# Attention stage: index copies on POOL, seven operations fewer on VectorE, constant products ahead of two waits of TensorE

## The chip, the cores and the metric

The kernel runs on one core of one Trainium2 chip. The metric is the device time of one execution, in microseconds. The core's engines are TensorE (PE, with its weight loads as PEld), VectorE (DVE), ScalarE (ACT), GpSimd (POOL) and SyncE (SP). They run side by side and are ordered by semaphores alone.

## What is computed

The reference runs four graph layers one after the other, with a layer norm after each; 6250 nodes with 160 numbers (64 scalars, 32 vectors of 3), 206250 edges. The change lies in the second, an attention layer. Cut to what matters:

```python
msg_s = (s_n @ Ws_src)[src] + (s_n @ Ws_dst)[dst]        # gathered rows, one per edge
msg_v = ...[src] + ...[dst]
w1 = rbf @ W_rbf
m1_s, m1_v = _cg_tp(msg_s, msg_v, y0, y1, w1...)
a = (m1_s @ W_alpha).reshape(e, H, AS_)
a = jnp.where(a > 0, a, 0.2 * a)
a = jnp.sum(a * alpha_dot, axis=-1, keepdims=True)       # one logit per head
ex = jnp.exp(a - amax[dst])
alpha = ex / (den[dst] + 1e-16)
val_s = m1_s @ Ws_val
val_v = jnp.einsum('ecx,cd->edx', m1_v, Wv_val) * jax.nn.sigmoid(val_s @ Wg)[..., None]
val_s = jax.nn.sigmoid(val_s)
m2_s, m2_v = _cg_tp(val_s, val_v, y0, y1, w2...)
h = ...(m2_s @ Ws_vlin, m2_v with Wv_vlin)
agg = jax.ops.segment_sum(alpha * h, dst, num_segments=n)
```

## The kernel before

The edges are padded to 1620 tiles of 128, one edge per partition. The stage in question is `edge_layer1`, which handles one tile per step. Its softmax is a running one: for each node a row of 328 numbers (`COMB`) in a table in HBM holds the node's projected features (160), the running maximum of 4 heads, and 4 x 41 accumulators. There are six such tables (`SLOTS`), and tile t works on table t mod 6. A tile reads the rows of its edges' nodes (gather to `crow`), updates them and writes them back (scatter, semaphore `written`), so a table may be read again, six tiles later, only when the write has landed.

All engines run the same software pipeline: `run_steps` makes one pass for the first six tiles, then a hardware loop whose body holds six steps (270 turns in all), so all engines pass a branch and fill some registers once in six steps (lines 98 and 99). In step s each engine works on several tiles: a = s - 2, b = s - 3, c = s - 4, and POOL on s and s - 5. The order on each engine is the order in which the code is written:

- SP loads keys, radial features (`rbf`) and edge geometry (`yt`) of a tile.
- POOL gathers `srow` (L1001) and `crow` (L1008) of tile s by the index columns `take`, which DVE has copied out, and scatters `crow` of tile s - 5 (L1015) by the column `put`.
- DVE copies the indices (L1198, L1199, L1207), adds the gathered rows (`mv`, L1203, L1204), forms the products of the first tensor product for a (`qs`, `qv`, `by_y1`, `pairs`, `m1`: L1213 to L1232), the sigmoid's affine part for b (`sg`, L1226), the gated values (`vv`, L1237), the leaky ReLU (`lr`, L1240), the products for b (`by_y2`, L1174), the maximum over the tile for c (`mx`, L1248), the logits (`lw`, L1251, summed in L1278 to `lg`), dot and cross products (L1183, L1184), the new maximum and the two differences (L1256 to L1262), the scaling of the row (L1266), the weighted heads (`hw`, L1270), the two masks of equal keys (L1275, L1276), the copy of the maximum into the row (L1281), and the row's last sum with PSUM's `ps_g` (L1284, semaphore `row_set`).
- ACT takes tanh and ReLU of b's projections (L1113, L1114), multiplies scalars by the geometry (L1099 to L1102) for a and for b, forms the exponentials (L1134, L1137) and copies both transposed tiles out of PSUM (L1143, L1149).
- PE forms the pairwise logits of c (`ps_x`, L1047, L1050), the radial weights of tile s - 1 (`ps_w`, L1059), transposes m1 of a and m2 of b (`ps_m`, L1036 for both, in the helper `turn`), projects m2 of c (`ps_h`, L1068, L1070), sums rows of equal nodes (`ps_g`, L1081, which waits for `hw` and the exponentials) and projects m1 of a (`ps_a`, L1087, L1090). All but L1047 are products in f32, which the trace shows as two instructions each; a transpose is one.

Of the kernel before, what the change touches and what calls it, by code (L numbers as in the profile page):

```python
# [6 lines left out]
I32 = mybir.dt.int32  # L7
# [913 lines left out]
def edge_layer1(nc, g, A, src_table, combs):  # L921
# [6 lines left out]
    with Phase(nc, "e1") as ph:  # L928
        two = range(2)

        def pair(name, shape):
            return [ph.sb(f"{name}{k}", shape) for k in two]
        WR, WG = ph.sb("WR", [16, 224]), ph.sb("WG", [64, CV])
        WS1, WV1, WS2, WV2 = ph.sb("WS1", [P, 160]), ph.sb("WV1", [P, CV]), ph.sb("WS2", [P, CS]), ph.sb("WV2", [P, CV])
        WvT, w2, adot = ph.sb("WvT", [64, P]), ph.sb("w2", [P, 2]), ph.sb("adot", [P, CS])
        rbf = [ph.sb(f"rbf{k}", [16, P]) for k in range(SLOTS)]
        keys = [ph.sb(f"keys{k}", [P, P]) for k in range(SLOTS)]
        takes = [[ph.sb(f"take{k}{q}", [P, 1], I32) for k in range(SLOTS)] for q in two]
        put = [ph.sb(f"put{k}", [P, 1], I32) for k in range(SLOTS)]
        yt = [ph.sb(f"yt{k}", [P, 10]) for k in range(SLOTS)]  # L940
        srow = [ph.sb(f"srow{k}", [P, D]) for k in range(SLOTS)]
        crow = [ph.sb(f"crow{k}", [P, COMB]) for k in range(SLOTS)]
# [13 lines left out]
        wl, made, wready, blank = (ph.sem(n) for n in ("weights", "made", "wready", "blank"))  # L956
        keys_in, rbf_in, yt_in = ph.sems_of("keys_in", SLOTS), ph.sems_of("rbf_in", SLOTS), ph.sems_of("yt_in", SLOTS)
        srow_in, crow_in, written = g.pool_dmas["e1"]
        (take_set, put_set, w_ps, mv_set, prods, sv1_set, by_y1_set, pairs_set, feats1, m1_t, m1T_set, a_ps, th_set, ra_set, sg_set,
         vv_set, lr_set, sv2_set, by_y2_set, feats2, m2_t, m2T_set, h_ps, masks, lw_set, lg_set, x_ps, mx_set, mn_set,  # L960
         dif_set, ex_set, kept, hw_set, scaled, g_ps, row_set, den_set) = (ph.sem(n) for n in (
             "take_set", "put_set", "w_ps", "mv_set", "prods", "sv1_set", "by_y1_set", "pairs_set", "feats1", "m1_t", "m1T_set",
             "a_ps", "th_set", "ra_set", "sg_set", "vv_set", "lr_set", "sv2_set", "by_y2_set", "feats2", "m2_t",
# [7 lines left out]
        with nc.Block() as block:  # L971
            @block.sync
            def _(sp):
# [3 lines left out]
                sp.dma_start(adot[:, :], A["w1_adot"].partition_broadcast(P)).then_inc(wl, 16)  # L977
# [15 lines left out]
            def _(pool):  # L993
                def step(s):
                    t = s
                    if t.exists():
                        pool.wait_ge(wl, 16 * 9)
                        pool.wait_ge(take_set, t.count(1))
                        if t.reuses(SLOTS):
                            pool.wait_ge(mv_set, t.count(1 - SLOTS))  # L1000
                        pool.indirect_dma_start(out=srow[t.j][:, :], out_offset=None, in_=src_table,  # L1001
                                                in_offset=bass.IndirectOffsetOnAxis(ap=takes[0][t.j][:, :], axis=0)).then_inc(srow_in[t.j], 16)
                    t = s
                    if t.exists():
                        pool.wait_ge(wl, 16 * 9)
                        if t.reuses(SLOTS):
                            pool.wait_ge(written[t.j], t.dma(1))
                        pool.indirect_dma_start(out=crow[t.j][:, :], out_offset=None, in_=combs[t.j][0:NP, :],  # L1008
                                                in_offset=bass.IndirectOffsetOnAxis(ap=takes[1][t.j][:, :], axis=0)).then_inc(crow_in[t.j], 16)
                    t = s.back(5)  # L1010
                    if t.exists():
                        pool.wait_ge(wl, 16 * 9)
                        pool.wait_ge(put_set, t.count(1))
                        pool.wait_ge(row_set, t.count(1))
                        pool.indirect_dma_start(out=combs[t.j], out_offset=bass.IndirectOffsetOnAxis(ap=put[t.j][:, :], axis=0),  # L1015
                                                in_=crow[t.j][:, :], in_offset=None).then_inc(written[t.j], 16)
# [5 lines left out]
            def _(pe):  # L1022
# [6 lines left out]
                def turn(t, m, ps, ready, half, free, out):  # L1029
# [9 lines left out]
                def step(s):  # L1039
                    a, b, c = s.back(2), s.back(3), s.back(4)  # L1040
                    if c.exists():
# [7 lines left out]
                        for h in range(4):  # L1049
                            ins = pe.matmul(ps_x[:, h * P:(h + 1) * P], bcast(lg[k][:, h:h + 1], (P, P)), g.ident[:, :],  # L1050
# [967 lines left out]
```

## Time and profile before

| | us |
|---|---|
| median of 3 runs | 26247.23 (26246.51 to 26274.95) |
| profiled execution, its own time | 26254.57 |
| its span | 26253.0 |

| engine | busy us | share of the span |
|---|---|---|
| PE | 19726.0 | 75% |
| PEld | 15142.2 | 58% |
| DVE | 19998.1 | 76% |
| ACT | 11682.9 | 45% |
| POOL | 12374.0 | 47% |

These shares are means over several stages. Before the attention stage lie the sorting of the edges and the first layer, behind it the node updates and two message layers. The timeline gives each operation's start and length; operations of one engine overlap by a part of their length, so what one costs is read from the next one's start. "Idle before" is time of the engine, and behind the arrow stands what ended it; "issue" means that the profile shows nothing that was waited for.

### The profile page before, as it was taken

What the parts mean: (1) busy time and instruction counts of PE and PEld (TensorE: products, weight loads), DVE (VectorE), ACT (ScalarE), POOL (GpSimd) and SP (SyncE); (2) the same over time, 40 slices, a digit from 0 to 9 for tenths busy, and PEclk for the clock granted to TensorE, in tenths of its full rate; (3) what the DMA queues carried; (4) which work ended last, traced back from release to release, by engine and by line L of the source; (5) the groups of instructions that cost most, each with busy time, mean ns of one, the idle gap of its engine ahead of it and who ended that gap; (6) DMA issues with size and microseconds to landing.
All of it is one profiled execution on the core that took longest, in us unless ns stands there. A gap on an engine that the chain in (4) does not pass through costs nothing. (4 is left out here: it accounts for less than half of the span.)

```text
span 26253.0 us, 473723 instructions
## 1 busy us (share of the span) xinstructions
PE 19726.0 (75%) x102170; PEld 15142.2 (58%) x102170; DVE 19998.1 (76%) x69550; ACT 11682.9 (45%) x39530; POOL 12374.0 (47%) x12287
## 2 busy tenths in 40 slices
PE   1466566666888888888888888875777887777788
PEld 1222222224777777777777777763555676555677
DVE  8333688886888888888888888887777666777666
ACT  0233344443666666666666666652333222333222
POOL 2777656664444444444444444434777002777200
PEclk6677788888888888888888888887999888999898
DMA  0466555555222222222222222223223000222100
GB/s 33 145 172 172 130 111 109 110 110 137 72 73 73 73 73 73 73 73 73 73 73 73 73 73 73 73 73 83 61 61 60 9 5 27 61 61 61 25 5 5
DMA packets 1776895, 1962.60 MB, mean 75 GB/s; under 512 B 754161, under 2 KB 1451745, under 8 KB 1776193
## 3 DMA queue, kind: packets, MB, share of 16 engines
q0 software_dynamic: 567456, 1314.26, 19.0%
q1 hardware_dynamic: 1209376, 647.65, 10.4%
q8 instruction: 23, 0.38, 0.0%
q14 instruction: 40, 0.32, 0.0%
HBM read 1399.54 MB, written 561.06 MB: 75 GB/s over the span
## 5 line engine op out<-in xcount | busy, mean ns | idle before, releaser
L1507 PE MATMUL e_sums<-e_feat,e_same 128*128 128x272 f32 x13824 | 3455.7, 404 | 1316.1 <-ACT e_feat L1528 1191.7
L1489 POOL DMA_INDIRECT e_rows<-x,e_take x3456 | 3589.4, 1039 | 1120.8 <-issue 1046.1
L1001 POOL DMA_INDIRECT e_srow<-src_table,e_take x1620 | 1570.9, 970 | 5291.5 <-issue 5171.7
L1507 PEld LDWEIGHTS e_sums<-e_feat,e_same 128*128 128x128 f32 x13824 | 2602.3, 193 | 2169.3 <-issue 1556.0
L1036 PE MATMUL e_ps_m<-ident,e_m 128*128 128x128 f32 x12960 | 2339.8, 309 | 868.6 <-DVE e_m L1232 733.6
L581 PE MATMUL e_sums<-e_feat,e_same 128*128 128x480 f32 x3456 | 1963.2, 724 | 1345.4 <-DVE e_feat L649 1345.3
L565 POOL DMA_INDIRECT e_rows<-table,e_take x1728 | 1939.8, 1123 | 1329.5 <-issue 1282.4
L1036 PEld LDWEIGHTS e_ps_m<-ident,e_m 128*128 128x128 f32 x12960 | 1588.7, 159 | 1528.8 <-DVE e_m L1232 1126.6
L581 PEld LDWEIGHTS e_sums<-e_feat,e_same 128*128 128x128 f32 x3456 | 801.7, 244 | 2506.8 <-issue 2405.7
L600 ACT ACTIVATE e_feat<-e_feat,e_pay 128x64 f32<-128x64 f32 x5184 | 1284.7, 334 | 1793.0 <-DVE e_feat L624 1755.1
L1050 PEld LDWEIGHTS e_ps_x<-ident,e_lg 128*128 128x128 f32 x12960 | 2012.2, 221 | 69.9
L1525 ACT ACTIVATE e_feat<-e_rows 128x640 f32<-128x640 f32 x864 | 636.7, 737 | 3028.1 <-DMA e_rows<-x,e_take 2931.9
L1050 PE MATMUL e_ps_x<-ident,e_lg 128*128 128x128 f32 x12960 | 1977.8, 303 | 0.0
L709 POOL TENSOR_TENSOR n_stats<-n_stats,n_power 128x1 f32<-128x1 f32 x250 | 145.4, 582 | 3865.5 <-DVE n_stats L694 3778.4
L1015 POOL DMA_INDIRECT comb<-e_crow,e_put x1620 | 1603.7, 990 | 515.4 <-issue 492.1
L1008 POOL DMA_INDIRECT e_crow<-comb,e_take x1620 | 1531.9, 946 | 582.1 <-issue 572.5
L322 POOL DMA_INDIRECT pay_rows<-order_stage,order_put x1620 | 1569.7, 969 | 493.6 <-issue 366.3
L1090 PEld LDWEIGHTS e_ps_a<-e_WV,e_m1T 128*128 128x128 f32 x9720 | 1547.1, 229 | 0.0
L363 PEld LDWEIGHTS order_ps_h<-order_feat,order_W 128*128 128x128 f32 x1620 | 338.5, 252 | 2055.6 <-DMA order_feat<-in_attr_T 1772.1
L1090 PE MATMUL e_ps_a<-e_WV,e_m1T 128*128 128x64 f32 x9720 | 1520.1, 302 | 0.0
L363 PE MATMUL order_ps_h<-order_feat,order_W 128*128 128x128 f32 x1620 | 505.2, 405 | 1288.6 <-DMA order_feat<-in_attr_T 1286.3
L1070 PE MATMUL e_ps_h<-e_WV,e_m2T 128*128 128x32 f32 x9720 | 1468.2, 291 | 0.0
(305 smaller groups left out, 52191.4 us busy)
## 6 DMA issues: line engine op xcount, KB each, us to landing
e_pay<-pay_rows SPq DMA_DIRECT2D x432, 470.0 KB, 3.9
order_keys<-key_row SPq DMA_DIRECT2D x810, 128.0 KB
e_keys<-key_row SPq DMA_DIRECT2D x1620, 64.0 KB, 2.8
e_rows<-x,e_take POOLq DMA_INDIRECT x3456, 2.6
order_feat<-in_attr_T SPq DMA_DIRECT2D x810, 64.0 KB
comb<-n_comb SPq DMA_DIRECT2D x300, 164.0 KB, 1.9
e_rows<-table,e_take POOLq DMA_INDIRECT x1728, 4.1
pay_rows<-order_stage,order_put POOLq DMA_INDIRECT x1620
```

Of the source, the lines that this page charges most:

```text
L322: pool.indirect_dma_start(out=pay_rows, out_offset=bass.IndirectOffsetOnAxis(ap=put[t.j][:, q:q + 1], axis=0), in_=stage[t.j][:, q, :], in ...
L565: pool.indirect_dma_start(out=rows[t.j][:, q, 0:D], out_offset=None, in_=table, in_offset=bass.IndirectOffsetOnAxis(ap=take[t.j][:, q:q + ...
L581: ins = pe.matmul(sums[b][q // G][:, 0:AGG0], same[b][:, q, :], feat[b][:, q, 0:AGG0], start=q % G == 0, stop=q % G == G - 1)
L1001: pool.indirect_dma_start(out=srow[t.j][:, :], out_offset=None, in_=src_table, in_offset=bass.IndirectOffsetOnAxis(ap=takes[0][t.j][:, :], ...
L1008: pool.indirect_dma_start(out=crow[t.j][:, :], out_offset=None, in_=combs[t.j][0:NP, :], in_offset=bass.IndirectOffsetOnAxis(ap=takes[1][t ...
L1015: pool.indirect_dma_start(out=combs[t.j], out_offset=bass.IndirectOffsetOnAxis(ap=put[t.j][:, :], axis=0), in_=crow[t.j][:, :], in_offset= ...
L1036: ins = pe.transpose(ps[:, c * P:(c + 1) * P], m[t.j % 2][:, c * P:(c + 1) * P], g.ident[:, :])
L1050: ins = pe.matmul(ps_x[:, h * P:(h + 1) * P], bcast(lg[k][:, h:h + 1], (P, P)), g.ident[:, :], start=False, stop=h == 3)
L1070: ins = pe.matmul(heads[:, :, 16 + 8 * q:24 + 8 * q], m2T[k][:, (q + 1) * P:(q + 2) * P], WV2[:, :], start=True, stop=True)
L1090: ins = pe.matmul(values[:, q], m1T[k][:, (q + 1) * P:(q + 2) * P], bcast(WV1[:, :].unsqueeze(1), (P, 2, CV)), start=True, stop=True)
L1489: pool.indirect_dma_start(out=rows[t.j][:, q, :], out_offset=None, in_=x, in_offset=bass.IndirectOffsetOnAxis(ap=take[t.j][:, q:q + 1], ax ...
L1507: ins = pe.matmul(sums[b][q // G][:, 512 * h:512 * h + HALF], same[b][:, q, :], feat[b][:, q, h * HALF:(h + 1) * HALF], start=q % G == 0, ...
```

## The change

1. The three index lists (source row, target row, place to write) become one tile `lists`, and POOL itself copies the three columns of its tile into `at` (128x3). Ahead of this copy it waits for the two gathers and the write of the tile six back (`srow_in`, `crow_in`, `written`). The three copies on DVE go.
2. `sg` goes: the factor 0.5 moves into the weights WS2, WV2, (1 + tanh) is formed within `vv` on DVE, and on ACT, for b, as a product with the geometry's column as scale and as bias.
3. `lr` goes: the logit is written as the sum of relu(0.8 a) x dot and of a column that TensorE gets from four more columns of WS1 (0.2 x weights x dot, 160 to 164 columns). ACT copies these four columns beside the ReLU. `lw` now follows `vv`.
4. The logits are stored behind the row (`crow` is four wider), so that both differences are one operation of eight columns.
5. The copy of the new maximum into the row moves from DVE to ACT (semaphore `kept`).
6. PE gets a product of two identity tiles (`fill`) ahead of two waits: 192 columns ahead of the transposes of m1, 256 ahead of the sum `ps_g`. What they write is overwritten.

```diff
-                        pool.wait_ge(take_set, t.count(1))
+                        if t.reuses(SLOTS):
+                            pool.wait_ge(srow_in[t.j], t.dma(1))
+                            pool.wait_ge(crow_in[t.j], t.dma(1))
+                            pool.wait_ge(written[t.j], t.dma(1))
+                        pool.tensor_copy(at[t.j][:, :], g.lists[:, :].rearrange("p (k t) -> p t k", k=3)[:, bass.ds(t.t(), 1), :].rearrange("p t k -> p (t k)")).then_inc(at_set, 1)
+                        pool.wait_ge(wl, 16 * 9)
+                        pool.wait_ge(at_set, t.count(1))
                         if t.reuses(SLOTS):
                             pool.wait_ge(mv_set, t.count(1 - SLOTS))
...
-                        pool.wait_ge(put_set, t.count(1))
+                        pool.wait_ge(at_set, t.count(1))
+                        pool.wait_ge(kept, t.count(1))
                         pool.wait_ge(row_set, t.count(1))
...
+                def fill(ps, columns):
+
+                    pe.matmul(ps[:, 0:columns].rearrange("p (k n) -> p k n", k=2), g.ident[:, :],
+                              bcast(g.ident[:, 0:columns // 2].unsqueeze(1), (P, 2, columns // 2)), start=True, stop=True)
+
+                def turn(t, m, ps, ready, half, free, out, filled):
+                    if t.reuses(1):
+                        pe.wait_ge(free, t.count(0))
+                    if filled:
+                        fill(ps, filled)
                     pe.wait_ge(ready, t.count(1))
                     pe.wait_ge(half, t.count(1))
-                    if t.reuses(1):
-                        pe.wait_ge(free, t.count(0))
                     for c in range(4):
...
+                        fill(ps_g, 256)
                         pe.wait_ge(hw_set, c.count(1))
                         pe.wait_ge(den_set, c.count(1))
...
+                    def times(to, v, c):
+                        if again:
+                            act.activation(to, v, ACT.Identity, scale=y(t, c), bias=y(t, c))
+                        else:
+                            act.activation(to, v, ACT.Copy, scale=y(t, c))
+                    times(m[:, 0:CS], p0, Y0)
                     for c in range(3):
-                        act.activation(m[:, (c + 1) * P:(c + 1) * P + CS], pv, ACT.Copy, scale=y(t, Y1 + c))
+                        times(m[:, (c + 1) * P:(c + 1) * P + CS], pv, Y1 + c)
...
+                        act.activation(ra[k][:, :, 0:16], ps_a[:, 0:CS].rearrange("p (h m) -> p h m", h=4), ACT.Relu, scale=0.8)
+                        act.activation(ra[k][:, :, 16:17], ps_a[:, 160:164].unsqueeze(2), ACT.Copy).then_inc(ra_set, 1)
...
+                        act.activation(crow[c.j][:, D:D + 4], mx[k][:, 4:8], ACT.Copy).then_inc(kept, 1)
...
-                        dve.tensor_copy(takes[0][t.j][:, :], g.key_i[0][:, bass.ds(t.t(), 1)])
-                        dve.tensor_copy(takes[1][t.j][:, :], g.key_i[1][:, bass.ds(t.t(), 1)]).then_inc(take_set, 1)
...
-                        dve.tensor_copy(put[a.j][:, :], g.put_i[:, bass.ds(a.t(), 1)]).then_inc(put_set, 1)
...
-                        dve.tensor_scalar(sg[kb][:, :], th[kb][:, :], 0.5, 0.5, ALU.mult, ALU.add).then_inc(sg_set, 1)
...
-                        dve.tensor_tensor(vv[kb][:, :].rearrange("p (c m) -> p c m", c=5), ps_a[:, 160:320].rearrange("p (c m) -> p c m", c=5),
-                                          bcast(sg[kb][:, CS:96].unsqueeze(1), (P, 5, CV)), ALU.mult).then_inc(vv_set, 1)
-
-                        dve.scalar_tensor_tensor(out=lr[kb][:, :], in0=ps_a[:, 0:CS], scalar=0.2, in1=ra[kb][:, :], op0=ALU.mult, op1=ALU.add).then_inc(lr_set, 1)
+                        if b.reuses(2):
+                            dve.wait_ge(sv2_set, b.count(-1))
+                        dve.scalar_tensor_tensor(out=vv[kb][:, :].rearrange("p (c m) -> p c m", c=5),
+                                                 in0=bcast(th[kb][:, CS:96].unsqueeze(1), (P, 5, CV)), scalar=1.0,
+                                                 in1=ps_a[:, 164:324].rearrange("p (c m) -> p c m", c=5), op0=ALU.add, op1=ALU.mult).then_inc(vv_set, 1)
+                        dve.tensor_tensor(lw[kb][:, :, :], ra[kb][:, :, :], adot[:, :, :], ALU.mult).then_inc(lw_set, 1)
...
-                        dve.tensor_tensor(lw[kb][:, :], lr[kb][:, :], adot[:, :], ALU.mult).then_inc(lw_set, 1)
...
-                        dve.tensor_tensor(dif[kc][:, 0:4], lg[kc][:, :], mx[kc][:, 4:8], ALU.subtract)
-                        dve.tensor_tensor(dif[kc][:, 4:8], row[:, D:D + 4], mx[kc][:, 4:8], ALU.subtract).then_inc(dif_set, 1)
+                        old = row[:, D:D + 4]
+                        dve.tensor_tensor(dif[kc][:, :].rearrange("p (g h) -> p g h", g=2),
+                                          bass.AP(old.tensor, old.offset, [old.ap[0], [COMB - D, 2], [1, 4]]),
+                                          bcast(mx[kc][:, 4:8].unsqueeze(1), (P, 2, 4)), ALU.subtract).then_inc(dif_set, 1)
...
-                        dve.tensor_reduce(lg[kb][:, :], lw[kb][:, :].rearrange("p (h m) -> p h m", h=4), AX.X, ALU.add).then_inc(lg_set, 1)
+                        dve.tensor_reduce(crow[b.j][:, COMB:COMB + 4], lw[kb][:, :, :], AX.X, ALU.add).then_inc(lg_set, 1)
                     if c.exists():
-                        dve.wait_ge(dif_set, c.count(1))
-                        dve.tensor_copy(row[:, D:D + 4], mx[kc][:, 4:8]).then_inc(kept, 1)
```

**POOL**, within the loop, from the first gather of a step, with its waits (the names of semaphores are those of the stage, e1; two of the write's three appear under names of another stage that holds the same number). Before:

```order
L1001 DMA e_srow<-src_table,e_take 128x160 [waits e1_mv_set,e1_take_set,e1_weights]
L1008 DMA e_crow<-comb,e_take 128x328 [waits e1_written0,e1_weights]
L1015 DMA comb<-e_crow,e_put 6528x328 [waits order_feat_in5,e1_put_set,e1_weights]
L1001 DMA e_srow<-src_table,e_take 128x160 [waits e1_mv_set,e1_take_set,e1_weights]
L1008 DMA e_crow<-comb,e_take 128x328 [waits e1_written1,e1_weights]
```

After:

```order
L1002 ISA [waits e1_crow_in0,e1_written0,e1_srow_in0,e1_weights]
L1002 COPY e_at<-lists 128x3
L1007 DMA e_srow<-src_table,e_at 128x160 [waits e1_mv_set,e1_at_set,e1_weights]
L1014 DMA e_crow<-comb,e_at 128x328 [waits e1_written0,e1_weights]
L1022 DMA comb<-e_crow,e_at 6528x328 [waits order_nl,order_keys_in1,e1_at_set,e1_weights]
```

In front of the first gather now stand the address of the copy with its waits, and the copy.

**VectorE**, within the loop, from the cross products of a to the new maximum of c. Before:

```order
L1184 TENSOR_TENSOR e_pairs<-e_by_y 128x96
L1226 TENSOR_SCALAR e_sg<-e_th 128x96
L1231 TENSOR_TENSOR e_m<-e_ps_w,e_pairs 128x32
L1232 TENSOR_TENSOR e_m<-e_pairs,e_ps_w 128x3x32
L1237 TENSOR_TENSOR e_vv<-e_ps_a,e_sg 128x160
L1240 SCALAR_TENSOR_TENSOR e_lr<-e_ps_a,e_ra 128x64
L1174 TENSOR_TENSOR e_by_y<-e_vv,e_yt 128x288
L1248 TENSOR_REDUCE e_mx<-e_ps_x 128x4
L1251 TENSOR_TENSOR e_lw<-e_lr,e_adot 128x64
L1183 TENSOR_REDUCE e_m<-e_by_y 128x32
L1184 TENSOR_TENSOR e_m<-e_by_y 128x3x32
L1256 TENSOR_TENSOR e_mx<-e_crow,e_mx 128x4
```

After:

```order
L1213 TENSOR_TENSOR e_pairs<-e_by_y 128x96
L1244 TENSOR_TENSOR e_m<-e_ps_w,e_pairs 128x32
L1245 TENSOR_TENSOR e_m<-e_pairs,e_ps_w 128x3x32
L1251 SCALAR_TENSOR_TENSOR e_vv<-e_th,e_ps_a 128x160
L1254 TENSOR_TENSOR e_lw<-e_ra,e_adot 128x68
L1203 TENSOR_TENSOR e_by_y<-e_vv,e_yt 128x288
L1262 TENSOR_REDUCE e_mx<-e_ps_x 128x4
L1212 TENSOR_REDUCE e_m<-e_by_y 128x32
L1213 TENSOR_TENSOR e_m<-e_by_y 128x3x32
L1270 TENSOR_TENSOR e_mx<-e_crow,e_mx 128x4
```

`sg` and `lr` are gone, and `lw` stands where `lr` was, ahead of `by_y` instead of behind `mx`.

## Rows read from the trace of the kernel before

**Rows 1.** One line of the kernel: duration in ns min/median/max, first and last start
```profile
L1248 DVE TENSOR_REDUCE e_mx<-e_ps_x x1620: 674/681/693, 6590.7 to 17639.5; 128x4 f32<-128x512 f32 x180
```

**Rows 2.** Attention stage: us, PE PEld DVE ACT POOL busy (x), PEclk, DMA share, GB/s
```profile
6600.00:17620.00 11020.00, 9593.75 (x59739) 8286.23 (x59737) 9508.62 (x48435) 6927.15 (x25832) 4690.08 (x4843) 0.87 0.25 73
```

**Rows 3.** Timeline of POOL: start, us, operation, x, idle time before it
```profile
12013.62 0.97 POOL L1001 DMA_INDIRECT e_srow<-src_table,e_take  x1 [2.71 <-issue]
12014.90 0.95 POOL L1008 DMA_INDIRECT e_crow<-comb,e_take  x1 [0.30 <-issue]
12016.15 0.99 POOL L1015 DMA_INDIRECT comb<-e_crow,e_put  x1 [0.30 <-issue]
12019.84 0.97 POOL L1001 DMA_INDIRECT e_srow<-src_table,e_take  x1 [2.70 <-issue]
```

**Rows 4.** Busy time by engine in stretches of steps, columns as in rows 2
```profile
12010.00:12024.00 14.00, 11.59 (x83) 9.61 (x82) 12.79 (x68) 9.49 (x37) 6.72 (x7) 1.00 0.30 87
12024.00:12038.00 14.00, 13.59 (x56) 12.44 (x56) 10.22 (x53) 7.12 (x28) 4.82 (x5) 0.51 0.20 55
...
12050.00:12052.00 2.00, 0.48 (x4) 0.32 (x3) 1.97 (x11) 1.59 (x7) 1.67 (x2) 0.90 0.15 35
```

**Rows 5.** Who waited for whom, 7000 to 17600: total us, times, longest
```profile
DVE e_take L1198 <- issue: 317.7, 259, 1.2
```

**Rows 6.** Timeline of VectorE, columns as in rows 3
```profile
12008.16 0.25 DVE L1184 TENSOR_TENSOR e_pairs<-e_by_y 128x96 f32<-128x96 f32 x1
...
12008.44 0.19 DVE L1231 TENSOR_TENSOR e_m<-e_ps_w,e_pairs 128x32 f32<-128x32 f32 x1
...
12008.71 0.32 DVE L1237 TENSOR_TENSOR e_vv<-e_ps_a,e_sg 128x160 f32<-128x160 f32 x1
...
12009.07 0.44 DVE L1174 TENSOR_TENSOR e_by_y<-e_vv,e_yt 128x288 f32<-128x288 f32 x1
...
12010.04 0.21 DVE L1251 TENSOR_TENSOR e_lw<-e_lr,e_adot 128x64 f32<-128x64 f32 x1
...
12010.17 0.25 DVE L1183 TENSOR_REDUCE e_m<-e_by_y 128x32 f32<-128x96 f32 x1
...
12012.65 0.14 DVE L1198 COPY e_take<-key_i 128x1 int32 x1
12012.72 0.14 DVE L1199 COPY e_take<-key_i 128x1 int32 x1
...
12012.79 0.33 DVE L1203 TENSOR_TENSOR e_mv<-e_srow,e_crow 128x160 f32<-128x160 f32 x1
...
12013.04 0.22 DVE L1204 TENSOR_TENSOR e_mv<-e_srow,e_crow 128x64 f32<-128x64 f32 x1
...
12013.34 0.29 DVE L1213 TENSOR_TENSOR e_qs<-e_ps_w,e_mv 128x128 f32<-128x128 f32 x1
```

**Rows 7.** Timeline of TensorE, two waits and their products
```profile
12009.09 0.63 PE L1036 MATMUL e_ps_m<-ident,e_m 128*128 128x128 f32 x4 [0.51 <-DVE e_m L1232]
...
12011.83 0.55 PE L1081 MATMUL e_ps_g<-e_hw,e_same 128*128 128x164 f32 x2 [0.52 <-DVE e_hw L1270]
...
12012.41 0.32 DVE L1284 TENSOR_TENSOR e_crow<-e_crow,e_ps_g 128x164 f32<-128x164 f32 x1
```

**Rows 8.** Timeline of ScalarE, three operations
```profile
12006.66 0.22 ACT L1114 ACTIVATE e_ra<-e_ps_a 128x64 f32<-128x64 f32 x1
...
12009.11 0.35 ACT L1099 ACTIVATE e_m<-e_sg,e_yt 128x64 f32<-128x64 f32 x1
...
12010.97 0.21 ACT L1134 ACTIVATE e_ex<-e_dif 128x8 f32<-128x8 f32 x1 [0.53 <-DVE e_dif L1262]
```

**Rows 9.** Issues of DMA, 7000 to 17600: x, median us to landing
```profile
comb<-e_crow,e_put POOLq DMA_INDIRECT x1553, 2.5
```

**Rows 10.** Groups on POOL: busy us, mean ns, idle before
```profile
L709 POOL TENSOR_TENSOR n_stats<-n_stats,n_power 128x1 f32<-128x1 f32 x200 | 110.4, 552 | 3778.4 <-DVE n_stats L694 3778.4
...
L182 POOL IOTA waste_i<- 128x1 int32 x1 | 0.1, 132 | 0.0
```

More of the change, by code:

```diff
@@ L933, in edge_layer1 @@
         WR, WG = ph.sb("WR", [16, 224]), ph.sb("WG", [64, CV])
-        WS1, WV1, WS2, WV2 = ph.sb("WS1", [P, 160]), ph.sb("WV1", [P, CV]), ph.sb("WS2", [P, CS]), ph.sb("WV2", [P, CV])
-        WvT, w2, adot = ph.sb("WvT", [64, P]), ph.sb("w2", [P, 2]), ph.sb("adot", [P, CS])
+        WS1, WV1, WS2, WV2 = ph.sb("WS1", [P, 164]), ph.sb("WV1", [P, CV]), ph.sb("WS2", [P, CS]), ph.sb("WV2", [P, CV])
+        WvT, w2, adot = ph.sb("WvT", [64, P]), ph.sb("w2", [P, 2]), ph.sb("adot", [P, 4, 17])
+        straight = ph.sb("straight", [P, CS])
         rbf = [ph.sb(f"rbf{k}", [16, P]) for k in range(SLOTS)]
         keys = [ph.sb(f"keys{k}", [P, P]) for k in range(SLOTS)]
-        takes = [[ph.sb(f"take{k}{q}", [P, 1], I32) for k in range(SLOTS)] for q in two]
-        put = [ph.sb(f"put{k}", [P, 1], I32) for k in range(SLOTS)]
+        at = [ph.sb(f"at{k}", [P, 3], I32) for k in range(SLOTS)]
         yt = [ph.sb(f"yt{k}", [P, 10]) for k in range(SLOTS)]
         srow = [ph.sb(f"srow{k}", [P, D]) for k in range(SLOTS)]
-        crow = [ph.sb(f"crow{k}", [P, COMB]) for k in range(SLOTS)]
+        crow = [ph.sb(f"crow{k}", [P, COMB + 4]) for k in range(SLOTS)]
         mv, qs, qv = pair("mv", [P, CS + 5 * CV]), pair("qs", [P, 2 * CS]), pair("qv", [P, 3 * CV])
@@ L1007, in step @@
                             pool.wait_ge(written[t.j], t.dma(1))
[L1008 to L1009 removed]
+                        pool.indirect_dma_start(out=crow[t.j][:, 0:COMB], out_offset=None, in_=combs[t.j][0:NP, :],
+                                                in_offset=bass.IndirectOffsetOnAxis(ap=at[t.j][:, 1:2], axis=0)).then_inc(crow_in[t.j], 16)
                     t = s.back(5)
@@ L1060, in step @@
                     if a.exists():
-                        turn(a, m1, ps_m1, feats1, sv1_set, m1T_set, m1_t)
+                        turn(a, m1, ps_m1, feats1, sv1_set, m1T_set, m1_t, 192)
                     if c.exists():
@@ L1096, in _, with products @@
             def _(act):
-                def products(t, m, p0, pv, qvs, out):
-                    act.activation(m[:, 0:CS], p0, ACT.Copy, scale=y(t, Y0))
+                def products(t, m, p0, pv, qvs, out, again):
+                    def times(to, v, c):
[4 more added lines that the diff above has]
+                    times(m[:, 0:CS], p0, Y0)
                     for c in range(3):
-                        act.activation(m[:, (c + 1) * P:(c + 1) * P + CS], pv, ACT.Copy, scale=y(t, Y1 + c))
+                        times(m[:, (c + 1) * P:(c + 1) * P + CS], pv, Y1 + c)
                     act.activation(m[:, P:4 * P].rearrange("p (c m) -> p c m", c=3)[:, :, CS:CS + CV],
@@ L1160, in _ @@
                 dve.tensor_copy(ident16[:, :], g.ident[:, :])
+                dve.memset(adot[:, :, 16:17], 1.0)
+                dve.tensor_copy(adot[:, :, 0:16], straight[:, :].rearrange("p (h m) -> p h m", h=4))
+                dve.scalar_tensor_tensor(out=lw[0][:, :, 0:16], in0=WS1[:, 0:CS].rearrange("p (h m) -> p h m", h=4), scalar=0.2,
+                                         in1=straight[:, :].rearrange("p (h m) -> p h m", h=4), op0=ALU.mult, op1=ALU.mult).then_inc(straightened, 1)
+                dve.wait_ge(straightened, 1)
+                dve.tensor_reduce(WS1[:, 160:164], lw[0][:, :, 0:16], AX.X, ALU.add)
                 dve.wait_ge(made, 1)
@@ L1879, in build @@
             sb = allocate(early)
-            g.key_i = [sb(f"key_i{k}", [P, NT], I32) for k in range(2)]
+            g.lists = sb("lists", [P, 3 * NT], I32)
+            g.key_i = [g.lists[:, k * NT:(k + 1) * NT] for k in range(2)]
             g.key_f = sb("key_f", [P, NT])
-            g.put_i = sb("put_i", [P, NT], I32)
+            g.put_i = g.lists[:, 2 * NT:3 * NT]
             g.before, g.waste, g.waste_i = sb("before", [P, P]), sb("waste", [P, 1]), sb("waste_i", [P, 1], I32)
```

76 lines of the change are left out of this document (33 added, 43 removed).

## The prediction

> **What bounds the kernel now.** Only the attention stage is touched, so I first cut it out of the span. Its line L1248 runs 1620 times, from 6590.7 to 17639.5 us [rows 1]: 11048.8 us over 1619 steps, 6.82 us a step, or 40.95 us for one turn of the loop (six steps), 270 turns. Second, the busy time in that stretch [rows 2]: PE 87%, DVE 86%, ACT 63%, POOL 43%, with a granted clock of 0.87. No engine is full and two are close, so shares don't name the bound. Third, therefore, single steps. By the gathers of POOL [rows 3] a quick step takes 6.22 us (12013.62 to 12019.84), 0.6 less than the mean. The clock explains most of it [rows 4]: from 12010 to 12024 it is 1.00 (2.4 GHz) and PE has idle time (11.59 of 14 us busy). From 12024 to 12038 it is 0.51 (1.2 GHz) and PE is busy for 13.59 of 14 us, DVE for only 10.22. So DVE and the engines that it waits for set a step at the upper clock, and PE at the lower one. The clock falls again after 12050 to 12052, where PE is busy for only 0.48 us: that is where the loop turns, and DVE stands still for 1.2 us once a turn (259 times in the stretch) [rows 5].
>
> A turn thus consists of six fast steps, 6 x 6.22 = 37.3 us, about 1.2 us for the turn, and the rest, 40.95 - 38.5 = 2.4 us, which is nearly all the price of the lower clock.
>
> **VectorE, operation by operation** (starts from [rows 6]; the seven are L1198, L1199, L1207, L1226, L1240, one of L1261/L1262, and L1281). What counts is not the duration (L1198 takes 0.14 us, L1251 0.21 [rows 6]) but how much earlier the next operation starts.
> - L1198, L1199: from 12012.65 to the start of L1203 at 12012.79, 0.14 us. All of it goes.
> - L1207: the next operation, L1213 at 12013.34, waits for L1204, which ends at 13.04 + 0.22 = 13.26. An operation that waits for the one before it starts 0.04 us after its end (next but one), so L1213 can start at 13.30. Saved: 0.04 us.
> - L1226: L1231 waits for L1184, which ends at 8.16 + 0.25 = 8.41, and starts at 8.44. It filled a wait. Saved: 0.
> - L1240: L1174 waits for L1237 (8.71 + 0.32 = 9.03) and starts at 9.07. Saved: 0. But the product L1251 moves into that hole, and L1183 follows L1248 directly: 10.17 - 10.04 = 0.13 us saved.
> - L1261 and L1262, of four columns each, become one of eight: the nearest pair, L1198 and L1199, starts 0.07 us apart (12.65, 12.72). Saved: 0.07 us.
> - L1281: L1284 starts 0.03 us after L1081 on PE ends (11.83 + 0.55 = 12.38) [rows 7]. Saved: 0.
>
> Together 0.38 us of 6.22: a fast step of 5.84 us on VectorE. Three of the seven are worth nothing.
>
> **ScalarE** gets two small operations, and four of its products, L1099 and L1101 on b, get a bias column. Before L1134, the exponential, it waits 0.53 us for VectorE [rows 8]. The price of a column as operand is the difference between L1114 (128x64, no column, 0.22 us) and L1099 (128x64, one column as scale, 0.35 us): 0.13 us. I take 0.1 us for each bias, between 0 and 0.13: 0.4 us together. VectorE reaches the input of the exponential 0.24 us earlier in its step (L1207, L1251 and L1262). So the idle 0.53 us is used up, 0.53 - 0.4 - 0.24 = -0.1: the exponential comes 0.1 us later than VectorE could use it, and a step is 5.94 us. The two small operations lie outside this stretch.
>
> **TensorE** gets a product of 192 columns ahead of L1036 on m1 and one of 256 ahead of L1081. Nearest rows [rows 7]: L1081 with 164 columns takes 0.55 us from start to end, two instructions. As these overlap in a run (four of 128 columns on L1036 in 0.63 us, 0.16 each), I estimate 0.3 and 0.35 us at the upper clock, within 0.25 to 0.8, and double at the lower one. The waits that they go into are 0.51 and 0.52 us, and both fit, the second narrowly, since m2's products on ACT now end later; I take 0 for it, with 0.1 as its bound. So 5.94 us a fast step, and 6 x 5.94 + 1.2 = 36.8 us. The second fill waits for row_set of the step before, done long ago. What the fills buy is activity where the clock falls: 0.3 us exactly in the stretch with 0.48 us busy in two, and 0.35 us in a neighbouring one. I don't expect every fall to go; I take half of the turns, and that a fall ends sooner, as PE then has no wait left: 0.8 to 1.2 us a turn instead of 2.4.
> At the lower clock nothing hides the fills: 1.3 us are added to a step that PE already fills.
>
> **POOL: the move that costs.** The index copies leave DVE for POOL, as one copy of 128x3, and it waits for `written` of the tile six back. POOL issued that write in the step just before. Before, the gather of srow went out ahead of that wait, and POOL idled 2.71 us for DVE's takes. Now one step of POOL is a closed ring:
> - the write, from its start to its landing, 2.5 us [rows 9];
> - from the landing to the copy's start: no such row. An operation of VectorE starts 0.04 us after what it waits for, a gather of POOL 0.76 (next line but one). I take 0.2: it is no DMA, but its address is worked out from the loop's register;
> - the copy: no such row. An IOTA of 128x1 on POOL takes 0.13 us, a TENSOR_TENSOR of 128x1 takes 0.55 [rows 10]. I take 0.15, as a copy does no arithmetic;
> - from the index being set to the gather's start: 13.62 - (12.72 + 0.14) = 0.76 [rows 3, 6];
> - gather to gather 14.90 - 13.62 = 1.28, and to the next write 16.15 - 14.90 = 1.25 [rows 3].
> Sum 6.14 us; with both unknowns low 5.96, both high 7.10, the copy alone high 6.54. I take 6.2 us, 37.2 a turn. POOL's own loop overhead hides behind the landing. The ring runs some steps ahead of DVE, so a slow step of PE doesn't add to it: the slower of the two averages counts.
> A copy of POOL beside a busy VectorE may also be held by it; no row of this stage has one, and rival 6 prices that.
> The Trainium skill ("GPSIMD Engine Reference", Specifications) says that POOL shares its SBUF interfaces with VectorE and contends with its operations of two SBUF inputs; the sum takes none of it.
>
> **The sum.** DVE and PE: 36.8 plus 0.8 to 1.2 for the clock, 37.6 to 38.0. POOL: 37.2. I take 38.0 us a turn. 40.95 - 38.0 = 2.95 us x 270 = 797 us off the profiled execution's 26254.6 us (span 26253.0), 25458. The median of the runs shown is 7 us lower: **25450 us**.
>
> **Rivals.**
> 1. The clock falls as before and the fills make it dearer. For: the worst turns have so little activity that 0.3 us isn't much. Against: both fills lie near the gap. A mean of 0.87 between 1 and 0.5 is a quarter of the time at the lower clock, 1.6 steps a turn, so the fills cost up to 1.3 x 1.6 = 2.1 us there. I take half, as PE without waits should bring the clock back sooner: 36.8 + 2.4 + 1.0 = 40.2 us a turn: 26050 us.
> 2. All works: the clock stays up and POOL's ring is below DVE's. 36.8 us a turn, -1120 us: 25130 us.
> 3. VectorE's time isn't won, because L1134, L1081 and ACT's longer products hold the step at 6.22 us. 37.3 + 1.2 + 0.8 = 39.3 us: 25800 us. The idle 0.53 us on ACT speaks against it.
> 4. Slower: POOL's ring. It decides from 6.82 us a step on, 0.7 more than my sum. With a copy of 0.55 us that starts 0.76 us after the landing a step takes 7.10 us, a turn 42.6, +1.65 x 270 = +446 us: 26700 us. Against it: both unknowns must be high at once, while the small operations of POOL without arithmetic take 0.13 us.
> 5. It does not do what it says: seven operations go, but the ring of POOL lies at 6.8 us (one unknown high, the other nearly), and nothing moves: 26250 us.
> 6. The copy is held by one VectorE operation, such as L1203 with 0.33 us [rows 6], in every step. POOL's ring is 6.2 + 0.33 = 6.5 us, 39.2 us a turn: 25780 us. L1001 to L1015 keep their times beside the busy VectorE, which speaks against it.
>
> **Chances.** Forecast (37.2 to 38.6 us a turn) 0.42; rival 1, 0.15; rival 2, 0.12; rival 3, 0.10; rival 4, 0.08; rival 5, 0.05; rival 6, 0.08. A measurement of this kernel tells about 0.2% (52 us) from no change. Faster by more than that: 0.42 + 0.15 + 0.12 + 0.10 + 0.08 = 0.87; within: 0.05; slower: 0.08. The range reaches from 36.7 us a turn, 25100 us, to 40.3, 26070 us. It takes in the forecast, rivals 1 to 3 and 6, and the copy at its upper bound (6.54 us a step), and leaves out what is above.
>
> **What would show it.** POOL's steps: if copy, gather, gather, write run without any wait for DVE and the copy waits for the landing, the ring is the bound, and its period is the step. DVE then waits for the gathers ahead of its first sum of a step. If DVE's fast steps are 5.8 to 5.9 us, the seven operations are priced right. The granted clock in 6600 to 17500 should rise from 0.87 to above 0.92; at 0.87 or less rival 1 holds. The copy on POOL at 0.15 us; at 0.5 or more the sum is wrong by 0.35 us a step (560 us in all). Other stages: unchanged to 0.1%.

## Result, and the profile after

| | before | after |
|---|---|---|
| median of runs on one chip, us | 26246.2 (10 runs) | **26056.3** (9 runs, 25982.8 to 26122.4) |
| profiled execution, span | 26253.0 | 25957.2 |

The ratio is 0.993, with a 95% interval of 0.9918 to 0.9943: the change takes off 190 us, where 797 were forecast. The time still lies within the stated range, 14 us below its upper end. The attention stage has it all. The profiled execution is 26 us or more quicker than each of the nine runs, so its rows show somewhat less of the loss than the median does. Two of kernel 3's four runs below were in a slower state (26088 and 26008 us) and are left out of its row; with them its median is 25884 us. The maximum's line, in the form of [rows 1], and the stage's window, in the form of [rows 2]:

```profile
L1262 DVE TENSOR_REDUCE e_mx<-e_ps_x x1620: 675/681/692, 6603.7 to 17334.4; 128x4 f32<-128x512 f32 x180
```

```profile
6600.00:17500.00 10900.00, 9770.24 (x66526) 8565.92 (x66526) 8815.58 (x37603) 7871.80 (x29187) 5196.64 (x6487) 0.96 0.27 75
```

10730.7 us over 1619 steps is 6.63 us a step and 39.8 us a turn in the profiled execution (40.95 before, 38.0 forecast). The granted clock has risen from 0.87 to 0.96, and VectorE is busy for 8816 us instead of 9509. Both were wanted, and yet a turn (six steps) won only 1.2 us. Who waits for whom, 7000 to 17600 (total us, times, longest):

```profile
POOL e_at L1002 <- DMA comb<-e_crow,e_at: 3111.2, 1554, 3.5
...
DVE e_crow L1298 <- PE e_ps_g L1095: 529.1, 1542, 1.5
DVE e_mv L1224 <- DMA e_crow<-comb,e_at: 522.3, 654, 3.5
...
POOL comb L1022 <- DVE e_crow L1298: 12.5, 3, 5.8
```

VectorE now waits in 654 steps for the gathered rows (L1224), for 522 us in all; before, it did not. POOL waits in every step for the landing of a write, and its own write waited for VectorE 3 times. That is the closed ring of the prediction. Its timeline where it runs undisturbed (as [rows 3]):

```profile
12006.35 0.99 POOL L1022 DMA_INDIRECT comb<-e_crow,e_at  x1 [0.30 <-issue]
12009.12 0.18 POOL L1002 COPY e_at<-lists 128x3 int32 x1 [1.78 <-DMA comb<-e_crow,e_at]
12010.08 1.00 POOL L1007 DMA_INDIRECT e_srow<-src_table,e_at  x1 [0.77 <-DVE e_mv L1225]
12011.38 0.95 POOL L1014 DMA_INDIRECT e_crow<-comb,e_at  x1 [0.30 <-issue]
12012.63 0.99 POOL L1022 DMA_INDIRECT comb<-e_crow,e_at  x1 [0.30 <-issue]
```

Write to copy 2.77 us (2.7 in the sum), copy 0.18 (0.15), copy to gather 0.78 (0.76), gather to gather 1.30 (1.28), to the next write 1.25 (1.25): 6.28 us, 0.14 above the worked-out 6.14. But the mean is 6.63. A stretch with late landings (the landing is the moment at which a transfer's semaphore says that it is complete), POOL first and then the queue of SP:

```profile
11543.53 0.99 POOL L1022 DMA_INDIRECT comb<-e_crow,e_at  x1 [0.30 <-issue]
11547.40 0.18 POOL L1002 COPY e_at<-lists 128x3 int32 x1 [2.88 <-DMA comb<-e_crow,e_at]
...
11550.90 0.99 POOL L1022 DMA_INDIRECT comb<-e_crow,e_at  x1 [0.30 <-issue]
11554.73 0.18 POOL L1002 COPY e_at<-lists 128x3 int32 x1 [2.84 <-DMA comb<-e_crow,e_at]
```

```profile
11543.65 0.33 SPq L982 DMA_DIRECT2D e_keys<-key_row  x1
...
11551.05 0.33 SPq L982 DMA_DIRECT2D e_keys<-key_row  x1
```

The copy starts 2.88 and 2.84 us after the write's end instead of 1.78, and in both steps SP issued the load of the keys (L982, 64 KB) 0.12 and 0.15 us after the write's start. In the quick step above the load came 1.48 us after it:

```profile
12007.83 0.33 SPq L982 DMA_DIRECT2D e_keys<-key_row  x1
```

Counted over 1551 steps of POOL: in 328 the copy comes over 2.1 us after the write's end, up to 3.5; these are the late landings below. All 284 writes that have a load of keys issued from 1 us before to 0.75 us after their start land late, 3.0 us or more after it (the median of all writes is 2.54). SP issues two smaller loads right behind the keys, of `rbf` (8 KB) and `yt` (5 KB), so the rows do not say which of the three it is. The mean step of 6.64 us is 6.28, 0.22 for late landings, 0.05 for rare waits of up to 1.9 us ahead of the gather of `crow` (the kernel before has them too), and 0.09 for copies and gathers that sometimes last longer (the copy 0.18 to 0.5 us).

VectorE's own step, where nothing of POOL is late:

```profile
12002.04 0.32 DVE L1298 TENSOR_TENSOR e_crow<-e_crow,e_ps_g 128x164 f32<-128x164 f32 x1 [0.23 <-PE e_ps_g L1095]
...
12006.71 0.33 DVE L1282 TENSOR_TENSOR e_crow<-e_crow,e_ex 128x164 f32<-128x164 f32 x1 [0.27 <-ACT e_ex L1156]
...
12008.02 0.32 DVE L1298 TENSOR_TENSOR e_crow<-e_crow,e_ps_g 128x164 f32<-128x164 f32 x1 [0.23 <-PE e_ps_g L1095]
```

12002.04 to 12008.02 is 5.98 us; 5.94 was forecast, with 0 to 0.1 for the second fill on the path. Such a step, with the clock up and no wait for POOL, is called a fast step below; the most frequent one in this execution is 5.99 us.

### The profile page after: what moved, and what is told of

Its sections match the earlier page's. It is cut to its first block and busy times, and to the rows that moved or that the text cites. A ratio compares the mean times of both kernels' runs of the same rounds, so it can differ in the third digit from the quotient of the medians.

```text
span 25957.2 us, 480478 instructions
## 1 busy us (share of the span) xinstructions
PE 19839.2 (76%) x108650; PEld 15376.4 (59%) x108650; DVE 19139.6 (74%) x58214; ACT 12590.5 (49%) x42770; POOL 12871.2 (50%) x13907
## 5 line engine op out<-in xcount | busy, mean ns | idle before, releaser
L1049 PE MATMUL e_ps_m<-ident,e_m 128*128 128x128 f32 x12960 | 2088.1, 285 | 1014.8 <-ACT e_m L1122 1002.7
L1116 ACT ACTIVATE e_m<-e_th,e_yt 128x64 f32<-128x64 f32 x6480 | 2324.6, 430 | 183.8 <-issue 9.7
L1049 PEld LDWEIGHTS e_ps_m<-ident,e_m 128*128 128x128 f32 x12960 | 1451.6, 144 | 1382.9 <-DVE e_m L1245 705.5
L1007 POOL DMA_INDIRECT e_srow<-src_table,e_at x1620 | 1642.7, 1014 | 1248.9 <-POOL e_at L1002 946.4
L1118 ACT ACTIVATE e_m<-e_qs,e_yt 128x64 f32<-128x64 f32 x6480 | 1723.1, 337 | 779.1 <-issue 748.1
L1002 POOL COPY e_at<-lists 128x3 int32 (+1 forms) x1620 | 352.2, 217 | 3247.8 <-DMA comb<-e_crow,e_at 3228.2
L1014 POOL DMA_INDIRECT e_crow<-comb,e_at x1620 | 1591.6, 982 | 572.1 <-issue 534.8
L1022 POOL DMA_INDIRECT comb<-e_crow,e_at x1620 | 1608.9, 993 | 510.0 <-issue 492.3
L1063 PEld LDWEIGHTS e_ps_x<-ident,e_crow 128*128 128x128 f32 x12960 | 1716.0, 192 | 44.4
L1063 PE MATMUL e_ps_x<-ident,e_crow 128*128 128x128 f32 x12960 | 1717.1, 276 | 0.0
```

The costliest lines, as they stand in the source:

```text
L1014: pool.indirect_dma_start(out=crow[t.j][:, 0:COMB], out_offset=None, in_=combs[t.j][0:NP, :], in_offset=bass.IndirectOffsetOnAxis(ap=at[t. ...
L1049: ins = pe.transpose(ps[:, c * P:(c + 1) * P], m[t.j % 2][:, c * P:(c + 1) * P], g.ident[:, :])
L1063: ins = pe.matmul(ps_x[:, h * P:(h + 1) * P], bcast(crow[c.j][:, COMB + h:COMB + h + 1], (P, P)), g.ident[:, :], start=False, stop=h == 3)
L1116: act.activation(to, v, ACT.Identity, scale=y(t, c), bias=y(t, c))
L1118: act.activation(to, v, ACT.Copy, scale=y(t, c))
```

## Experiments

The theory after the result: the new ring of POOL (write, landing, copy, gathers, write) sets the step, and late landings make it longer. The rivals: the lower clock, the fills or ScalarE's longer products hold VectorE. The expectations were written before each run. The kernel before took 26242 us (median, beside the first four kernels below), 26257 (next four) and 26274 (last three) on the same chips; every ratio is to it.

| kernel | us | ratio, 95% interval | us a step | clock, whole kernel |
|---|---|---|---|---|
| the change | 26056.3 | 0.993 (0.9918 to 0.9943) | 6.63 | 0.901 |
| 1 split index | **25359.9** | 0.9665 (0.9649 to 0.9681) | 6.26 | 0.912 |
| 2 no fills | 25897.7 | 0.9873 (0.9856 to 0.9889) | 6.58 | 0.866 |
| 3 split, no fills | 25580.9 and 25760.0 | 0.975 and 0.982 | 6.39 | 0.879 |
| 4 before with fills | 25782.1 | 0.9823 (0.9807 to 0.984) | 6.54 | 0.909 |
| 5 copy twice | 27295.3 | 1.0403 (1.0385 to 1.042) | 7.42 | 0.880 |
| 6 two idle copies on VectorE | 25907.3 | 0.9877 (0.986 to 0.9893) | 6.49 | 0.906 |
| 7 keys after copy | 25599.5 | 0.9752 (0.9736 to 0.9768) | 6.41 | 0.906 |
| 8 before, copies on POOL | 26282.2 | 1.0008 (0.9998 to 1.0018) | 6.81 | 0.850 |
| 9 split, no bias | 25259.0 | 0.9615 (0.9599 to 0.9631) | 6.18 | 0.907 |
| 10 split, one fill | 25550.3 | 0.972 (0.9704 to 0.9736) | 6.35 | 0.888 |
| 11 indices on VectorE | 25760.2 | 0.9803 (0.9787 to 0.982) | 6.47 | 0.909 |

"Us a step" is the distance of the maximum's first and last start in the profiled execution, over 1619; the clock is that of the profiled execution too. Counts of steps and turns are of the profiled execution of each kernel.

**1. Open the ring.** POOL copies the two gather indices without waiting for the write, and the third index behind the second gather.

```diff
-                            pool.wait_ge(written[t.j], t.dma(1))
-                        pool.tensor_copy(at[t.j][:, :], g.lists[:, :].rearrange("p (k t) -> p t k", k=3)...
+                        pool.tensor_copy(at[t.j][:, :], g.lists[:, 0:2 * NT].rearrange("p (k t) -> p t k", k=2)...
...
+                        pool.tensor_copy(put[t.j][:, :], g.put_i[:, bass.ds(t.t(), 1)]).then_inc(put_set, 1)
```

> The change, but POOL copies only the two gather indices ahead of the gathers (waiting for the two gathers of the tile six back, not for its write) and copies the index of the write behind the second gather, which waits for that write anyway. Theory 1 (POOL's closed ring write, landing, copy, two gathers sets the changed kernel's step at 6.64 us while VectorE's own step is 5.99): the ring opens, the step falls to 6.1 to 6.3 us including the loop's turn and the falls of the clock that are left, 350 to 550 ns a step less than the change: 25300 to 25500 us. Theory 2 (the fills on TensorE and the lower clock hold the step): POOL's wait was only filled slack, the time stays within 50 us of the change's 26056 us. Theory 3 (ScalarE's bias products and the hidden operations on VectorE hold it): the same, no change.

Measured 25359.9 us, 696 less than the change, with all its copies still on POOL. Its timeline:

```profile
12009.47 0.95 POOL L1015 DMA_INDIRECT e_crow<-comb,e_at  x1 [0.30 <-issue]
12010.43 0.19 POOL L1017 COPY e_put<-lists 128x1 int32 x1
12012.12 0.99 POOL L1024 DMA_INDIRECT comb<-e_crow,e_put  x1 [1.50 <-DVE e_crow L1300]
12013.11 0.20 POOL L1003 COPY e_at<-lists 128x2 int32 x1
```

POOL waits for VectorE again (1.50 us), and a step is 6.04 us with the clock up. The clock falls in 30 of 270 turns. The ring was the bound. The 696 us that it cost are more than the 607 that were missing from the forecast: kernel 1 lies 90 us below the 25450 us of the forecast.

**2 and 3. Without the fills**, in the change and in kernel 1.

```diff
-                        turn(a, m1, ps_m1, feats1, sv1_set, m1T_set, m1_t, 192)
+                        turn(a, m1, ps_m1, feats1, sv1_set, m1T_set, m1_t, 0)
...
-                        fill(ps_g, 256)
```

> The change without its two constant products on TensorE. Theory 1 (POOL's ring is the bound at 6.64 us a step): the granted clock in the stage falls from 0.96 back to about 0.87, but most of the lower clock's price hides behind the ring: 26050 to 26200 us. Theory 2 (the fills and the clock are what the change gains or loses by): without them all of the gain goes and the time is 26250 us or more if they help, or it falls below 25900 us if they cost more than they bring.

> The index of the write copied behind the second gather, as in e1_split_index, and no constant products. Theory 1: with POOL's ring open VectorE's savings show by themselves, 0.2 to 0.25 us a step, while the lower clock still costs some 2.4 us a turn: 25800 to 25900 us, 400 us above e1_split_index. Theory 2 (removed operations of VectorE are worth nothing at the lower clock): 26200 us.

Kernel 2 is 159 us faster than the change, where 26050 to 26200 us was expected. The clock is down as expected and costs nothing to be seen under POOL's ring, but the gain was not foreseen. POOL's wait for the landing, 7000 to 17000, in the change and in kernel 2:

```profile
POOL e_at L1002 <- DMA comb<-e_crow,e_at: 3014.8, 1506, 3.5
POOL e_at L1002 <- DMA comb<-e_crow,e_at: 2954.3, 1519, 3.6
```

That is 2.00 and 1.94 us a step, and the step is 0.05 us shorter (6.63 to 6.58): the gain is in this wait. Late landings went from 328 of 1551 steps to 280 of 1548. So the fills did not cost by their own time on POOL's ring; without them SP issues the load of the keys within 1 us of the write in 17% of the steps instead of 29%.

VectorE's fast step in kernel 2 is 5.89 us instead of 5.99. Kernel 10, which leaves out the second fill alone, has the same 0.1 us, so it is the second that stands on the path. In kernel 3 the fast step is 5.95 instead of 6.04, and it is still 221 and 400 us slower than kernel 1, with a fall of the clock in 260 turns (25800 to 25900 us was expected). With the ring open the fills are worth more than their 0.1 us.

**4. The fills alone** in the kernel before.

> The kernel before, with the two constant products alone. Theory 1: they raise the granted clock in the stage from 0.87 to about 0.95 and take back most of the 2.4 us a turn that the lower clock costs, 1.5 to 2 us: 25700 to 25850 us. Theory 2 (the products delay TensorE's real work, as they fill waits only narrowly): 26250 us or more at the same raised clock.

25782.1 us, 460 less than before. The clock falls in 86 of 270 turns, and the fast step stays at 6.23 us.

**5. Lengthen the ring** by a second copy that the gather waits for.

```diff
+                        pool.tensor_copy(spare[:, :], at[t.j][:, :]).then_inc(spare_set, 1)
...
+                        pool.wait_ge(spare_set, t.count(1))
```

> The change with one more index copy on POOL (at to a spare tile, and a wait for it) between the copy and the first gather. Theory 1 (POOL's ring of write, landing, copy, gathers is closed in every step and sets it): each step grows by the whole of it, 0.18 us for the copy and 0.05 to 0.1 us for the wait, 1620 x 0.25 = 400 us more than the change's 26056 us: 26400 to 26500 us. Theory 2 (POOL has slack): within 60 us of the change.

```profile
12009.92 0.99 POOL L1026 DMA_INDIRECT comb<-e_crow,e_at  x1 [0.30 <-issue]
12013.46 0.19 POOL L1003 COPY e_at<-lists 128x3 int32 x1 [2.55 <-DMA comb<-e_crow,e_at]
12013.78 0.18 POOL L1006 COPY e_spare<-e_at 128x3 int32<-128x3 int32 x1
12014.73 1.02 POOL L1011 DMA_INDIRECT e_srow<-src_table,e_at  x1 [0.77 <-POOL e_spare L1006]
```

The copy adds 0.32 us (13.46 to 13.78), and the step grows by 0.79, three times the 0.25 that was expected (27295 us instead of 26400 to 26500). Landings are now late in 1066 of 1561 steps (2.55 us of waiting here instead of 1.78): the mean from the write's start to the copy is 3.44 us instead of 2.99. POOL's ring is on the path at full price. The key load is issued within 1 us of the write's start in 78% of the steps instead of 29%; that the slower step shifts it there is the likely reason, and no run shows it apart.

**6. Give VectorE work back.** It copies two indices that nobody reads.

```diff
+                        dve.tensor_copy(idle[0][s.j][:, :], g.key_i[0][:, bass.ds(s.t(), 1)])
+                        dve.tensor_copy(idle[1][s.j][:, :], g.key_i[1][:, bass.ds(s.t(), 1)]).then_inc(idle_set, 1)
```

> The change with two index copies of 128x1 put back at the start of VectorE's step, into tiles that nobody reads. Theory 1 (POOL's ring is the bound, VectorE waits for the gathers): 0.15 us a step more on VectorE disappear in its wait, within 80 us of the change's 26056 us, perhaps below it. Theory 3 (VectorE's ring of 5.99 us is near enough to count): 1620 x 0.15 = 240 us more, 26300 us.

25907.3 us: 149 faster with more work, where 80 us at most were expected. Late landings went from 328 steps to 118 in the profiled execution, which at 25764 us is the quickest of the four runs (the others 25888 to 25973). VectorE has slack here. Its masks are what SP waits for before it loads keys again, so its operations move the load against the write; that part is read from the program and from the counts.

**7. Hold the key load** until POOL's copy of that tile is done. As SP issues its loads in order, the two smaller ones behind the keys are held too.

```diff
+                    sp.wait_ge(at_set, t.count(1))
                     sp.dma_start(keys[t.j][:, :], g.key_row[bass.ds(t.t() * P, P)].partition_broadcast(P)).then_inc(keys_in[t.j], 16)
```

> The change, but SP issues the load of a tile's keys (64 KB) only after POOL's index copy of the same tile, that is after POOL's write has landed. Theory 1 (in a quarter of the steps the write lands 0.8 to 1.4 us late because the key load is issued within 1 us of the write's start, 0.22 us a step on the mean, and this is on the ring): late landings vanish, the step falls from 6.64 to 6.4 us, 350 us less than the change: 25650 to 25800 us. Theory 2 (landings are late for another reason, or it isn't on the path): within 60 us of the change.

```profile
POOL e_at L1003 <- DMA comb<-e_crow,e_at: 2761.3, 1544, 2.2
```

25599.5 us, 457 less than the change and 50 below the range expected, from one wait more (361 between the two profiled executions, 0.22 us a step). The longest wait for the landing is 2.2 us instead of 3.5, 8 steps have a late one instead of 328, and the ring is 6.41 us. So SP's loads beside the write made it land late. Without late landings the kernel is still 240 us slower than kernel 1: that much the ring costs by its other parts.

**8. The move alone** in the kernel before.

> The kernel before with the move of the three index copies from VectorE to POOL alone. Theory 1 (POOL's ring at 6.3 to 6.6 us a step, VectorE at 6.05 us plus the loop's turn and the full price of the lower clock, 6.65 us a step): 26000 to 26200 us, at most 250 us less than before. Theory 2 (the move only takes 0.18 us off VectorE's step and POOL has room): 26241 - 290 = 25950 us.

26282.2 us, no difference, 80 us above the range expected for it. VectorE's three copies are gone and its fast step falls from 6.23 to 6.08 us, but a step takes 6.81 us in the mean. POOL's write now waits for VectorE's row in many steps:

```profile
POOL comb L1020 <- DVE e_crow L1278: 565.6, 285, 3.0
```

These waits are 0.33 us a step, and POOL's ring without them is 6.48 us. VectorE's own mean would be some 6.67 us, an estimate: the 6.82 of the kernel before less the 0.15 by which the fast step fell. So POOL waits for VectorE in some steps and VectorE for POOL in others, and the step is longer than either needs; the clock is also a little lower (0.85 instead of 0.86), which may be a part of it. In 92 steps the landing is late although no load of keys is issued within 1 us of the write; most of these have one 1.2 to 1.9 us before it, so that the last of SP's loads, issued 1.04 us behind the keys, falls within 1 us. Whether that is the cause stays open.

**9. Kernel 1 without the bias** on four of ScalarE's products.

```diff
-                            act.activation(to, v, ACT.Identity, scale=y(t, c), bias=y(t, c))
+                            act.activation(to, v, ACT.Copy, scale=y(t, c))
```

> The version with the split index copies, with a plain copy instead of the copy with bias for the four products of b (the + y is left out, so the output is not the reference's; it prices the bias alone). Theory A, the bias stands on VectorE's path: ScalarE ends its four products later by four times 0.095 us, the exponential follows without a pause, and VectorE waits for the exponential; the step falls from 6.04 us to about 5.95, 1620 steps give about 25,210 us (25,130 to 25,290). Theory B, the bias is hidden by VectorE's own work: 25,360 us within 40.

This kernel leaves out the + y, so its output is not the reference's; it only prices the bias. 25259.0 us. The four products are 4 x 0.095 us shorter on ScalarE, and the fast step falls from 6.04 to 5.93 us, through VectorE's wait for the exponential. The clock gives some of it back (84 turns with a fall instead of 30). The bias is on the path.

**10. Kernel 1 with one fill**, the 192 columns.

> The version with the split index copies, without the fill of 256 columns and with the fill in the other wait. Theory A, one fill holds the clock nearly as well as two, and the one left out had delayed the row's product by 0.1 us: the step falls to about 5.95 us with the clock still falling in few turns, about 25,250 us. Theory B, the clock falls again in a third of the 270 turns or more, as it does without both fills (25,884 us): 25,450 to 25,750 us.

25550.3 us, 190 above kernel 1. The fast step is 5.95 us, but in 224 turns the step behind the loop's end has a lower clock. The fill that stands on the path earns more than its 0.1 us.

**11. The change with the index copies back on VectorE.**

> The change with the gather and put indices copied by VectorE again, as in the kernel before, everything else as changed: four operations fewer on VectorE and the two fills. Theory A, GpSimd's ring is the bound of the change and the copy made it one: VectorE's step is then 5.99 us plus one small copy, about 6.17 us, and the kernel takes about 25,600 us (25,500 to 25,700), 450 us less than the change. Theory B, the ring is at its limit with or without the copy (the late landings alone hold it): the step stays at 6.5 us or above, 25,950 to 26,100 us.

25760.2 us, 296 less than the change, 60 above the range expected. The fast step is 6.17 us, as expected; the step at the loop's end takes 7.55 us instead of 7.20, and the clock falls in 101 turns, which the expected 25,600 did not have. In the form that it had, the move of the copies cost more than it won.

## Why the prediction was wrong in size

- **POOL's ring, the step that failed.** The sum took 6.2 us a step; the mean is 6.63. Where undisturbed its parts nearly held (6.28 against the worked-out 6.14). The term that failed is the landing, 2.5 us [rows 9]: a median of a kernel in which write and key load kept apart (29 of 1500 steps near each other). With both free to drift, the landing comes mostly 0.8 to 1.1 us later in a fifth of the steps: 0.22 us a step. Another 0.14 are longer copies, gathers and rare waits, which the sum did not have. Kernel 7 shows the first part: without late landings the ring is 6.41 us, 38.5 a turn, still above the 37.5 of kernel 1. So the conclusion that POOL lies below the rest (37.2 against 38.0) failed even without them. Of the 696 us that the ring cost, 457 go with the late landings and 240 with the rest of it.
- **"The slower of the two averages counts"** held in the change, where POOL's write waited for VectorE 3 times in all: the ring's average was wrong, not the rule. Kernel 8 speaks against it as a general rule: a ring of 6.48 us without its waits, some 6.67 for VectorE, and a step of 6.81.
- **Rival 6** named the place and nearly the ring's size (6.5 us, 25780 us), but another cause: a copy held by VectorE. The copy takes 0.18 us as a rule, 0.22 in the mean. **Rival 1** has the measured time within 6 us (26050 us), by luck: its clock of 0.87 did not come.
- **VectorE: right in the sum.** 5.98 us against 5.94. Its terms are less sure. Taking off the 0.1 us of the fill (kernel 2) and the 0.11 of the bias (kernel 9) leaves some 5.77 us, an estimate across kernels, where 5.84 was worked out; a fill taken at 0 made up for it. That three of seven operations are worth nothing was not measured one by one. Kernel 11 drops four and wins 0.06 us a fast step over kernel 4 (6.17 against 6.23); the prediction's terms give 0.20 less 0.1 for ScalarE and 0.1 for the fill, which is 0.
- **ScalarE: right.** 0.1 us for each bias and -0.1 on the path; the starts of L1116, with bias, lie 0.095 us further apart than those of L1118, without, and kernel 9 wins 0.11.
- **Fills: mostly right.** The second costs 0.1 on the path, the upper bound, where 0 was taken. The first costs nothing to be seen. Their gain was under-rated: 1.2 us of 2.4 a turn was taken for both, and kernel 4 alone won 460 us, 1.7 us a turn.
- **Clock: right.** 0.96 in the stage, over the 0.92 given as the sign; rival 1 (0.87) is out. Rival 2 falls with the ring of 6.63 us, rival 3 with the fast step of 5.98; rivals 4 and 5 have the ring as the bound too, but at 7.10 and 6.8 us.

The version to keep is kernel 1: 25360 us, 3.35% under the kernel before and 2.7% under the change. Two things are open, as no run was made for them: what lengthens copies and gathers (the ring's 0.14 us), and which of SP's three loads makes the write land late.

## What to carry to other kernels

Before a copy moves to another engine, close the loop of what it waits for: if its wait is for that engine's own last DMA, the landing time becomes part of the step. Take only the index that needs the late event behind that event, and let the others go ahead. A landing time read in one schedule is not a constant: look at which transfers run beside it, and whether they keep their distance from it.

## What the runs showed of the hardware that was not expected

- A scatter of 128 rows lands 1.5 us after its issue has ended, and mostly 2.4 to 2.7 us after it when SP issues the load of 64 KB, with its two smaller ones behind it, from 1 us before to 0.75 us after the scatter's start. Ordering these loads after the copy gave 457 us back (kernel 7).
- One product on VectorE takes longer when a scatter's issue on POOL starts within it. The first `by_y` product, in kernel 1 and in kernel 11 (groups: busy us, mean ns, idle):

```profile
L1205 DVE TENSOR_TENSOR e_by_y<-e_mv,e_yt 128x288 f32<-128x288 f32 x1534 | 757.8, 494 | 0.0
```

```profile
L1199 DVE TENSOR_TENSOR e_by_y<-e_mv,e_yt 128x288 f32<-128x288 f32 x1484 | 669.6, 451 | 0.0
```

In kernel 1 it takes 504 ns in the steps in which the scatter starts within it, and 451 in the others; in kernel 8 it is 482 (569 steps) and 451. These 0.05 us are as much as kernel 1's fast step (6.04) lies above the change's (5.99). The Trainium skill ("GPSIMD Engine Reference", Specifications) says that POOL shares its SBUF interfaces with VectorE, with contention for VectorE's instructions that have two SBUF inputs. Both inputs of this product, `mv` and `yt`, lie in SBUF, so the rows of kernels 1 and 8 fit that. Others do not: in the change the scaling of the row (L1282), with two SBUF inputs too, takes 329 ns whether a scatter starts within it (159 steps) or not, and in the change six scatters start within `by_y` itself, which stays at 450 ns. So the cause is not shown, and no run parts the issue from its data.
- More work made the kernel faster (kernel 6, two copies, -149 us): when a transfer starts relative to another engine's counted for more than busy time (118 late landings instead of 328).
